# Layer norm moments of a fused adapter and attention kernel: epsilon as a third, empty group of the aggregation

## The chip, the cores and the metric

One core of one Trainium2 chip runs the whole program in one launch. The time is device microseconds of that core, as a median of several executions. One execution was recorded by the hardware profiler; its engines are named as the profile names them: PE (TensorE matmuls) and PEld (its weight loads), DVE (VectorE), ACT (ScalarE), POOL (GpSimd), SP (SyncE).

## What is computed

The input is 32 sequences of 32 tokens with 256 features (1024 tokens). Four layers follow each other: an adapter with a layer norm (layer 0), an attention with two MLPs (layer 1), and two more adapters with layer norms (layers 2 and 3). Each sequence has a role (0 to 2) that picks the adapter's weights. Cut to what matters here:

```python
# layers 0, 2, 3
h = gelu(x @ W_down[role] + b_down[role])            # 256 -> 128
y = x + h @ W_up[role] + b_up[role]                  # 128 -> 256
mean = mean(y, -1)
var = mean(square(y - mean), -1)
out = (y - mean) * rsqrt(var + 1e-5) * gamma[role] + beta[role]

# layer 1
attn = softmax(q @ k.T / 16) @ v @ Wp + bp
cms = gelu(attn @ cW1 + cb1) @ cW2 + cb2 + one_hot(code)
mod = gelu(concat(attn, cms) @ mW1 + mb1) @ mW2 + mb2
out = clip(x + cms + mod, 0, 1)
```

## The kernel before

The tokens are sorted by role into 8 windows of 128 tokens (4 sequences each). Windows 4 and 5 may mix two roles and go through two sets of weights each. An adapter layer treats one window at a time, in steps named in `plan` (L114): `load` brings the window's features to the partitions, `down` puts the residual into a PSUM bank and multiplies by the down weights (L713, L715, L720), ACT applies gelu (L914, L919), `up` multiplies by the up weights into the same bank (L735). The bank then holds y, tokens on the partitions, 256 features along the row.

Then comes the layer norm. DVE runs `moments` (L1218): `bn_stats` turns each row of 256 into six numbers (two groups, each with its count, its mean and its sum of squared differences; L1220), `bn_aggr` joins them into mean and variance (L1221), and a `tensor_scalar` adds epsilon to the variance (L1222). POOL raises the result to the power -0.5 (`rstd`, L1476). In layers 0 and 2 DVE subtracts the mean and multiplies by that power in one instruction (`center`, L1286), PE transposes the result (`turn`, L745), and ACT or, for windows 4 and 5, DVE applies gamma and beta (L930, L942, L1265, L1267). In layer 3 DVE subtracts the mean and multiplies by gamma first (`close`, L1304), which doesn't need the power, and multiplies by the power and adds beta later (`finish`, L1311). The rows then leave: windows 0 to 5 through an indirect DMA that POOL issues (L1491), windows 6 and 7 through DMAs of SP and ACT (L513).

There are 24 such layer norms: 16 in "lane A" (layers 0 and 2, tiles statsA, mvA, rstdA) and 8 in "lane B" (layer 3, statsB, mvB, rstdB), each with four slots that are used in turn.

The order on every engine is written out by hand: `plan` is one list of steps, each engine walks through it and runs its share of each step. Engines meet at semaphores. Within DVE, the helper `link` (L1025) lets an instruction raise a semaphore of DVE's own and makes DVE wait for it, so that the next instruction finds the result in memory. The first two instructions of `moments` are linked:

```python
link(dve.bn_stats(st[:, k, :], y))
link(dve.bn_aggr(mv[:, k, :], st[:, k, :]))
dve.tensor_scalar(var[:, k, 0:1], mv[:, k, 1:2], LN_EPS, None, ALU.add).then_inc(done, 1)
```

At the end of the plan the steps of window 7 stand in this order: down 3,7; up 3,7; finish 3,6; close 3,7; finish 3,7. So DVE runs moments of window 7, L1311 of window 6, L1304 and L1311 of window 7. POOL runs in that stretch: power of 5, store of 4, power of 6, store of 5, power of 7.

At the start POOL writes constants (L1421 to L1437) and raises the semaphore `constants` three times: after the small ones, after the identity matrix, after bu_rows is cleared. SP waits for the third before it loads the up biases (L568), the first large weight tile of the MLP (L540) and the adapter weights (L548, L551).

Of the kernel before, what the change touches and what calls it, by code (L numbers as in the profile page):

```python
# [16 lines left out]
F32 = mybir.dt.float32  # L17
# [3 lines left out]
ALU = mybir.AluOpType  # L21
# [3 lines left out]
P = 128  # L25
# [127 lines left out]
def build(nc, a, out):  # L153

    steps = plan()
    with ExitStack() as ctx:
# [110 lines left out]
        statsA = place("statsA", [P, YSLOTS, 6], F32)  # L267
        mvA = place("mvA", [P, YSLOTS, 2], F32)
        rstdA = place("rstdA", [P, YSLOTS, 2], F32)
        statsB = place("statsB", [P, YSLOTS, 6], F32)  # L270
        mvB = place("mvB", [P, YSLOTS, 2], F32)
        rstdB = place("rstdB", [P, YSLOTS, 2], F32)
# [749 lines left out]
        def _(dve):  # L1022
# [195 lines left out]
            def moments(y, st, mv, var, k, done):  # L1218

                link(dve.bn_stats(st[:, k, :], y))  # L1220
                link(dve.bn_aggr(mv[:, k, :], st[:, k, :]))  # L1221
                dve.tensor_scalar(var[:, k, 0:1], mv[:, k, 1:2], LN_EPS, None, ALU.add).then_inc(done, 1)  # L1222
# [46 lines left out]
            def up(layer, c):  # L1269
                if layer == 3:  # L1270
                    dve.wait_ge(upB_ps, c + 1)
                    moments(bank[chain_bank(3, c)][:, 0:D], statsB, mvB, rstdB, c % YSLOTS, varB_ready)
                else:
# [4 lines left out]
                    moments(y, statsA, mvA, rstdA, k, varA_ready)  # L1278

            def center(layer, c):  # L1280
# [5 lines left out]
                dve.tensor_scalar(yA[k][:, :], bank[chain_bank(layer, c)][:, 0:D], mvA[:, k, 0:1], rstdA[:, k, 1:2],  # L1286
# [8 lines left out]
            def close(layer, c):  # L1295
# [6 lines left out]
                if c >= YSLOTS:  # L1302
                    dve.wait_ge(out_done[k], 16 * (c // YSLOTS))
                dve.scalar_tensor_tensor(out=yB[k][:, :], in0=bank[chain_bank(3, c)][:, 0:D], scalar=mvB[:, k, 0:1],  # L1304
                                         in1=tables_of(c)[0], op0=ALU.subtract, op1=ALU.mult).then_inc(normB_ready, 1)

            def finish(layer, c):
# [3 lines left out]
                dve.scalar_tensor_tensor(out=yB[k][:, :], in0=yB[k][:, :], scalar=rstdB[:, k, 1:2],  # L1311
# [100 lines left out]
        def _(pool):  # L1412
# [20 lines left out]
            pool.memset(power[:, :], -0.5)  # L1433
            link(pool.memset(ident[:, :], 0.0))
# [38 lines left out]
            def rstd(var, k, ready, n, done):  # L1473

                pool.wait_ge(ready, n)
                pool.tensor_tensor(var[:, k, 1:2], var[:, k, 0:1], power[:, :], ALU.pow).then_inc(done, 1)  # L1476

            def up(layer, c):
                if layer == 3:
                    rstd(rstdB, c % YSLOTS, varB_ready, c + 1, rstdB_ready)  # L1480
                else:
                    i = lane_a(layer, c)
                    rstd(rstdA, i % YSLOTS, varA_ready, i + 1, rstdA_ready)
# [45 lines left out]
```

## Time and profile before

| What | Value |
|---|---|
| median of 3 runs | 201.69 us (201.48 to 202.1) |
| profiled execution, its own time | 201.33 us |
| profiled execution, span from first to last instruction | 199.5 us |
| PE busy | 181.7 us (91%) |
| DVE busy | 117.7 us (59%), 306 instructions |
| ACT busy | 80.1 us (40%) |
| POOL busy | 44.6 us (22%), 70 instructions |
| chain that ended last | PE 80%; DVE 8%; DMA 4%; ACT 3%; issue 2%; POOL 1% |
| mean granted TensorE clock | 0.990 |

Busy shares tell how full an engine is over the whole span. The chain is the sequence of work that ended last, followed back from the last instruction; its shares say on whose work the end waited. "issue" in it is time in which an engine waited for nothing that the profile shows. The profiled execution's time lies 1.8 us above its span (what stands before the first and behind the last recorded instruction), and 0.36 us under the median of the runs.

### The profile page before, as it was taken

To read this page: it belongs to the slowest core of one execution; us is meant where nothing else is said; L and a number is where in the kernel's file an instruction comes from. 1 tells how busy PE (TensorE), PEld (TensorE's weight loads), DVE (VectorE), ACT (ScalarE), POOL (GpSimd) and SP (SyncE) were. 2 spreads that over 40 slices of the span, in tenths; PEclk is the share of its full clock that TensorE was granted. 3 is DMA by queue.
4 is the path that set the end of the run, shared out by engine and by line. 5 is a ranking of instruction groups with operands and counts; after the bars stand their busy time and mean duration, and the time that the engine had idled before them with its cause. 6 is when DMAs were issued, how large, how long until landed. Compare 5 with 4: busy or idle time off the path is not lost.

```text
span 199.5 us, 3067 instructions
## 1 busy us (share of the span) xinstructions
PE 181.7 (91%) x1005; PEld 154.1 (77%) x1005; DVE 117.7 (59%) x306; ACT 80.1 (40%) x162; POOL 44.6 (22%) x70
## 2 busy tenths in 40 slices
PE   0489998989999999999999999999999999999960
PEld 0467886888978888778888888888889889997840
DVE  2998688699669615984183532032533185478782
ACT  0453464455597603682055444003445334211320
POOL 8287457100000005000060000000111041343271
PEclk9999999999999999999999999999999999999996
DMA  3777779981603030140000033000200230230002
GB/s 107 222 208 239 230 241 258 270 265 37 210 0 108 2 105 0 52 162 0 0 0 0 0 109 105 0 0 0 58 0 24 81 108 26 81 106 26 30 26 81
DMA packets 18586, 17.83 MB, mean 89 GB/s; under 512 B 2049, under 2 KB 16970, under 8 KB 18570
## 3 DMA queue, kind: packets, MB, share of 16 engines
q1 hardware_dynamic: 16696, 14.59, 24.5%
q0 software_dynamic: 1024, 2.37, 4.2%
q10 hardware_dynamic: 850, 0.67, 1.0%
q8 instruction: 8, 0.13, 0.3%
q14 instruction: 8, 0.07, 0.1%
HBM read 16.58 MB, written 1.05 MB: 88 GB/s over the span
## 4 chain that ended last, share of the span: by engine, by line
PE 80%; DVE 8%; DMA 4%; ACT 3%; issue 2%; POOL 1%; DVEq 0%; ACTq 0%
PE bank L616 19%; PE bank L618 19%; PE bank L617 19%; PE bank L720 6%; PE bank L735 6%; PE bank L713 3%; PE bank L786 2%; DMA x_tok<-in_x,from_row_i 2%; DMA role_col_i<-in_itok_B 2%; PE bank L745 1%; PE bank L715 1%; PE bank L678 1%; PE bank L775 1%; PE bank L691 1%; DVE cms_l L1387 1%
## 5 line engine op out<-in xcount | busy, mean ns | idle before, releaser
L1366 DVE TENSOR_TENSOR g_l<-g_full,g_h 128x512 fp32r<-128x512 f32 x32 | 21.7, 689 | 32.4 <-ACT g_h L1001 32.2
L998 ACT ACTIVATE g_full<-bank,vecs 128x512 f32<-128x512 f32 x32 | 22.1, 691 | 42.2 <-PE bank L618 39.3
L1476 POOL TENSOR_TENSOR rstdA<-rstdA,power 128x1 f32<-128x1 f32 x16 | 10.1, 633 | 65.0 <-DVE rstdA L1222 64.9
L1001 ACT ACTIVATE g_h<-bank,vecs 128x512 fp32r<-128x512 f32 x32 | 22.0, 686 | 0.0
L1503 POOL TENSOR_TENSOR x1T<-x1T,cms_full 128x512 f32<-128x512 f32 x4 | 6.0, 1496 | 57.8 <-DVE cms_full L1381 57.7
L616 PE MATMUL bank<-g_h,mw_h 128*128 128x256 f32 (+1 forms) x48 | 15.7, 328 | 0.0
L618 PE MATMUL bank<-g_h,mw_l 128*128 128x256 f32 (+1 forms) x48 | 15.3, 318 | 0.0
L617 PE MATMUL bank<-g_l,mw_h 128*128 128x256 f32 (+1 forms) x48 | 15.2, 318 | 0.0
L616 PE MATMUL bank<-ao_h,mw_h 128*128 128x512 f32 x32 | 13.2, 413 | 0.0
L616 PE MATMUL bank<-ao_h,cw_h 128*128 128x512 f32 x32 | 12.8, 400 | 0.2
L618 PE MATMUL bank<-ao_h,mw_l 128*128 128x512 f32 x32 | 12.5, 391 | 0.0
L617 PE MATMUL bank<-ao_l,cw_h 128*128 128x512 f32 x32 | 12.5, 390 | 0.0
L616 PE MATMUL bank<-cms_h,mw_h 128*128 128x512 f32 x32 | 12.5, 390 | 0.0
L618 PE MATMUL bank<-ao_h,cw_l 128*128 128x512 f32 x32 | 12.5, 390 | 0.0
L618 PE MATMUL bank<-cms_h,mw_l 128*128 128x512 f32 x32 | 12.5, 390 | 0.0
L617 PE MATMUL bank<-ao_l,mw_h 128*128 128x512 f32 x32 | 12.5, 390 | 0.0
L617 PE MATMUL bank<-g_l,cw_h 128*128 128x512 f32 x32 | 12.5, 389 | 0.0
L616 PE MATMUL bank<-g_h,cw_h 128*128 128x512 f32 x32 | 12.5, 389 | 0.0
L618 PE MATMUL bank<-g_h,cw_l 128*128 128x512 f32 x32 | 12.4, 389 | 0.0
L617 PE MATMUL bank<-cms_l,mw_h 128*128 128x512 f32 x32 | 12.4, 389 | 0.0
L1286 DVE TENSOR_SCALAR yA<-bank,mvA,rstdA 128x256 f32<-128x256 f32 x16 | 8.7, 541 | 3.6 <-POOL rstdA L1476 3.6
L1381 DVE TENSOR_TENSOR cms_full<-bank,target 128x512 f32<-128x512 f32 x4 | 2.8, 692 | 13.0 <-PE bank L618 13.0
(259 smaller groups left out, 439.4 us busy)
## 6 DMA issues: line engine op xcount, KB each, us to landing
stage<-in_L_cond_mW SPq DMA_DIRECT2D x6, 512.0 KB, 3.4
stage<-in_L_cond_cW SPq DMA_DIRECT2D x4, 512.0 KB, 6.4
wdA<-in_L_cond_W_down SPq DMA_DIRECT2D x14, 128.0 KB, 2.3
wuA<-in_L_cond_W_up SPq DMA_DIRECT2D x14, 128.0 KB, 3.0
wdB<-in_L_cond_W_down SPq DMA_DIRECT2D x12, 128.0 KB, 2.6
wuB<-in_L_cond_W_up SPq DMA_DIRECT2D x12, 128.0 KB, 3.6
wd_last<-in_L_cond_W_down SPq DMA_DIRECT2D x4, 128.0 KB, 2.5
wu_last<-in_L_cond_W_up SPq DMA_DIRECT2D x4, 128.0 KB, 2.3
```

The costliest lines, as they stand in the source:

```text
L616: pe.matmul(dst, w[0], x[0], start=first, stop=False)
L617: pe.matmul(dst, w[0], x[1], start=False, stop=False)
L618: return pe.matmul(dst, w[1], x[0], start=False, stop=last)
L713: pe.matmul(bank[b][:, m * P:(m + 1) * P], x[:, m, :], ident[:, :], start=(m == 0), stop=False, is_transpose=True, skip_group_check=True)
L720: mm = pe.matmul(bank[b][:, D + part * P:D + (part + 1) * P], wd[:, k, :], x[:, k, :], start=False, stop=(k == KD - 1), skip_group_check=True)
L735: mm = pe.matmul(dst, h[:, part, :], wu[:, :], start=False, stop=(part == len(turns) - 1), skip_group_check=True)
L998: act.activation(g_full[n % 2][:, 0:width], bank[b][:, 0:width], ACT.Gelu, bias=bias)
L1001: act.activation(g[0][:, j, 0:width], bank[b][:, 0:width], ACT.Gelu, bias=bias).then_inc(g_high, 1)
L1286: dve.tensor_scalar(yA[k][:, :], bank[chain_bank(layer, c)][:, 0:D], mvA[:, k, 0:1], rstdA[:, k, 1:2], ALU.subtract, ALU.mult).then_inc(no ...
L1366: dve.tensor_tensor(g[1][:, j, 0:width], g_full[n % 2][:, 0:width], g[0][:, j, 0:width].bitcast(F32), ALU.subtract).then_inc(g_ready, 1)
L1476: pool.tensor_tensor(var[:, k, 1:2], var[:, k, 0:1], power[:, :], ALU.pow).then_inc(done, 1)
L1503: pool.tensor_tensor(half, half, cms_full[:, m, :], ALU.add).then_inc(sum_ready, 1)
```

## The change

`bn_aggr` joins as many groups as it is given. The statistics tile gets nine numbers for a slot instead of six. The last three are a third group, written once at the start by POOL: its count and its mean are 0, its sum of squared differences is epsilon times 256. `bn_stats` writes the first six as before, `bn_aggr` reads all nine and divides by the total count of 256, so that its variance already holds epsilon. The `tensor_scalar` of L1222 goes, with the wait in front of it. POOL's power reads the variance from mv and writes its result beside it (a third column of mv); the tiles rstdA and rstdB go. Four small memsets are added on POOL at the start, between that of `power` and that of the identity matrix. DVE waits for `constants` to be 3 where slot 0 is used, and `close` waits for the semaphore that `bn_aggr` now raises (before, the link behind `bn_aggr` had seen to that). No other instruction is added, removed or reordered.

```diff
-        statsA = place("statsA", [P, YSLOTS, 6], F32)
-        mvA = place("mvA", [P, YSLOTS, 2], F32)
-        rstdA = place("rstdA", [P, YSLOTS, 2], F32)
+        statsA = place("statsA", [P, YSLOTS, 9], F32)
+        mvA = place("mvA", [P, YSLOTS, 3], F32)
...
-            def moments(y, st, mv, var, k, done):
-
-                link(dve.bn_stats(st[:, k, :], y))
-                link(dve.bn_aggr(mv[:, k, :], st[:, k, :]))
-                dve.tensor_scalar(var[:, k, 0:1], mv[:, k, 1:2], LN_EPS, None, ALU.add).then_inc(done, 1)
+            def moments(y, st, mv, k, done):
+
+                if k == 0:
+                    dve.wait_ge(constants, 3)
+                link(dve.bn_stats(st[:, k, 0:6], y))
+                dve.bn_aggr(mv[:, k, 0:2], st[:, k, :]).then_inc(done, 1)
...
-                dve.tensor_scalar(yA[k][:, :], bank[chain_bank(layer, c)][:, 0:D], mvA[:, k, 0:1], rstdA[:, k, 1:2],
+                dve.tensor_scalar(yA[k][:, :], bank[chain_bank(layer, c)][:, 0:D], mvA[:, k, 0:1], mvA[:, k, 2:3],
...
+                dve.wait_ge(varB_ready, c + 1)
                 dve.scalar_tensor_tensor(out=yB[k][:, :], in0=bank[chain_bank(3, c)][:, 0:D], scalar=mvB[:, k, 0:1],
                                          in1=tables_of(c)[0], op0=ALU.subtract, op1=ALU.mult).then_inc(normB_ready, 1)
...
             pool.memset(power[:, :], -0.5)
+            for st in (statsA, statsB):
+                pool.memset(st[:, :, 6:8], 0.0)
+                pool.memset(st[:, :, 8:9], LN_EPS * D)
             link(pool.memset(ident[:, :], 0.0))
...
-                pool.tensor_tensor(var[:, k, 1:2], var[:, k, 0:1], power[:, :], ALU.pow).then_inc(done, 1)
+                pool.tensor_tensor(mv[:, k, 2:3], mv[:, k, 1:2], power[:, :], ALU.pow).then_inc(done, 1)
```

## Rows read from the trace of the kernel before

**Rows 1.** Stretch from 133 us: busy time of each engine, PEclk, DMA share, GB/s
```profile
133.00:180.00 47.00, 47.00 (x298) 42.15 (x297) 21.91 (x61) 16.94 (x36) 8.32 (x12) 1.00 0.17 52
```

**Rows 2.** Single lines: duration ns min/median/max, first and last start, forms
```profile
L1221 DVE BATCH_NORM_AGGREGATE mvA<-statsA x16: 181/182/184, 18.6 to 186.2; 128x2 f32<-128x6 f32 x16
L1222 DVE TENSOR_SCALAR rstdA<-mvA x16: 153/154/155, 18.9 to 186.4; 128x1 f32<-128x1 f32 x16
L1476 POOL TENSOR_TENSOR rstdA<-rstdA,power x16: 547/560/848, 20.4 to 186.6; 128x1 f32<-128x1 f32 x16
```

**Rows 3.** Chain of waits from 180 us: start us, us, what
```profile
181.91 0.19 DVE mvA L1221
...
182.13 0.17 DVE rstdA L1222
...
182.37 0.85 POOL rstdA L1476
...
183.25 0.55 DVE yA L1286
```

**Rows 4.** Timeline at 182 us: start us, us, engine, line, what [idle before <-releaser]
```profile
182.29 0.49 DVE L1311 SCALAR_TENSOR_TENSOR yB<-yB,rstdB,table_beta 128x256 f32<-128x256 f32 x1
...
183.84 0.44 PE L745 MATMUL bank<-ident,yA 128*128 128x128 f32 x2 [0.22 <-DVE yA L1286]
```

**Rows 5.** Timeline of the tail from 190 us, same columns
```profile
190.72 0.74 POOL L1476 TENSOR_TENSOR rstdB<-rstdB,power 128x1 f32<-128x1 f32 x1 [0.60 <-DVE rstdB L1222]
...
193.63 0.43 DVE L1220 BATCH_NORM_STATS2 statsB<-bank 128x6 f32<-128x256 f32 x1 [0.54 <-PE bank L735]
193.68 1.03 POOL L1491 DMA_INDIRECT out<-yB,from_row_i  x1 [0.18 <-issue]
194.10 0.18 DVE L1221 BATCH_NORM_AGGREGATE mvB<-statsB 128x2 f32<-128x6 f32 x1
194.31 0.15 DVE L1222 TENSOR_SCALAR rstdB<-mvB 128x1 f32<-128x1 f32 x1
194.48 0.48 DVE L1311 SCALAR_TENSOR_TENSOR yB<-yB,rstdB,table_beta 128x256 f32<-128x256 f32 x1
194.74 0.65 POOL L1476 TENSOR_TENSOR rstdB<-rstdB,power 128x1 f32<-128x1 f32 x1
194.88 0.48 DVE L1304 SCALAR_TENSOR_TENSOR yB<-bank,mvB,table_gamma 128x256 f32<-128x256 f32 x1
...
195.55 0.48 DVE L1311 SCALAR_TENSOR_TENSOR yB<-yB,rstdB,table_beta 128x256 f32<-128x256 f32 x1 [0.19 <-POOL rstdB L1476]
```

**Rows 6.** Timeline from 38 to 44 us, softmax of the first half, same columns
```profile
38.20 0.15 DVE L1222 TENSOR_SCALAR rstdA<-mvA 128x1 f32<-128x1 f32 x1
...
39.92 1.28 ACT L969 ACT_TABLE_LOAD   x1
...
41.21 0.31 ACT L969 ACTIVATE weighed<-dots 128x128 f32<-128x128 f32 x1
...
41.56 0.29 DVE L1343 TENSOR_REDUCE total<-weighed 128x4 f32<-128x128 f32 x1
...
42.41 1.25 DVE L1353 STREAM_TRANSPOSE probs_T<-probs 32x128 f32<-32x128 f32 x4
...
43.01 0.58 ACT L950 COPY values_tok<-bank 128x512 f32<-128x512 f32 x1 [0.85 <-PE bank L618]
...
43.77 2.02 PE L786 MATMUL bank<-probs_T,values_tok 128*128 128x128 f32 x16 [0.80 <-ACT values_tok L950]
```

**Rows 7.** Timeline of the start, same columns
```profile
1.35 0.09 POOL L1430 MEMSET bounds<- 128x4 f32 x1
...
1.66 0.20 POOL L1434 MEMSET ident<- 128x128 f32 x1
...
5.23 0.40 SPq L540 DMA_DIRECT2D stage<-in_L_cond_cW  x1
...
9.59 1.24 POOL L1445 DMA_INDIRECT x_tok<-in_x,from_row_i  x1 [3.73 <-DVE from_row_i L1100]
```

More of the change, by code:

```diff
@@ L266, in build @@
         yB = [place(f"yB{i}", [P, D], F32) for i in range(YSLOTS)]
-        statsA = place("statsA", [P, YSLOTS, 6], F32)
-        mvA = place("mvA", [P, YSLOTS, 2], F32)
-        rstdA = place("rstdA", [P, YSLOTS, 2], F32)
-        statsB = place("statsB", [P, YSLOTS, 6], F32)
-        mvB = place("mvB", [P, YSLOTS, 2], F32)
-        rstdB = place("rstdB", [P, YSLOTS, 2], F32)
+        statsA = place("statsA", [P, YSLOTS, 9], F32)
+        mvA = place("mvA", [P, YSLOTS, 3], F32)
+        statsB = place("statsB", [P, YSLOTS, 9], F32)
+        mvB = place("mvB", [P, YSLOTS, 3], F32)
         table = {}
@@ L1271, in up @@
                     dve.wait_ge(upB_ps, c + 1)
-                    moments(bank[chain_bank(3, c)][:, 0:D], statsB, mvB, rstdB, c % YSLOTS, varB_ready)
+                    moments(bank[chain_bank(3, c)][:, 0:D], statsB, mvB, c % YSLOTS, varB_ready)
                 else:
@@ L1277, in up @@
                     dve.wait_ge(upA_ps, i + 1)
-                    moments(y, statsA, mvA, rstdA, k, varA_ready)
+                    moments(y, statsA, mvA, k, varA_ready)
             def center(layer, c):
@@ L1310, in finish @@
                 dve.wait_ge(normB_ready, c + 1)
-                dve.scalar_tensor_tensor(out=yB[k][:, :], in0=yB[k][:, :], scalar=rstdB[:, k, 1:2],
+                dve.scalar_tensor_tensor(out=yB[k][:, :], in0=yB[k][:, :], scalar=mvB[:, k, 2:3],
                                          in1=tables_of(c)[1], op0=ALU.mult, op1=ALU.add).then_inc(out_ready, 1)
@@ L1471, in fold_low, with rstd @@
                             ).then_inc(token_tables_in, 16)
-            def rstd(var, k, ready, n, done):
+            def rstd(mv, k, ready, n, done):
                 pool.wait_ge(ready, n)
-                pool.tensor_tensor(var[:, k, 1:2], var[:, k, 0:1], power[:, :], ALU.pow).then_inc(done, 1)
+                pool.tensor_tensor(mv[:, k, 2:3], mv[:, k, 1:2], power[:, :], ALU.pow).then_inc(done, 1)
             def up(layer, c):
                 if layer == 3:
-                    rstd(rstdB, c % YSLOTS, varB_ready, c + 1, rstdB_ready)
+                    rstd(mvB, c % YSLOTS, varB_ready, c + 1, rstdB_ready)
                 else:
                     i = lane_a(layer, c)
-                    rstd(rstdA, i % YSLOTS, varA_ready, i + 1, rstdA_ready)
+                    rstd(mvA, i % YSLOTS, varA_ready, i + 1, rstdA_ready)
             def finish(layer, c):
```

## Prediction

> **What bounds the kernel now.** I read the chain of waits first, then single lines for durations, then the timeline at each place where an epsilon addition (L1222) stands on the chain. Of 24 additions only three are on it: at 38.20, at 182.13 and at 194.31 us. The other 21 lie beside other work. The largest part of that cover shows in the stretches: from 133 to 180 us PE is busy for 47.00 of 47.00 us, while DVE has 21.91 us of work [rows 1]; whatever DVE saves there, PE doesn't notice. From 180 us on the chain leaves PE again and again [rows 3], and behind 193.6 us PE has nothing left to do. So the question is not what 24 instructions cost, but what three places are worth.
>
> **The unit.** In a norm that is on the chain, aggregation starts at 181.91, the addition at 182.13, and it takes 0.154 us [rows 2, 3]: POOL is released by something that ends at 182.28, and starts 0.09 us later. Without the addition it is released by the aggregation's own end, 181.91 + 0.18 = 182.09. One passage is therefore worth 0.19 us, not the 0.15 us of the instruction: the link between the two goes with it (0.04 us).
>
> The aggregation now reads nine numbers instead of six. The trace has no nine-number form. Lower bound: nothing. Upper bound: in proportion to the numbers, 0.18 x 3/6 = 0.09 us more. Between them, a one-element instruction takes 154 ns and the aggregation of two groups 182 ns, so 28 ns at most hang on the two groups, 14 ns on one [rows 2]. I take 0.01 us a passage, since a short DVE instruction here is nearly all fixed cost.
>
> Here a rule of the Trainium skill would size the unit otherwise. Page "VectorE: DVE Perf Modes", section "The TRN2 errata", gives an SBUF to SBUF instruction 58 cycles plus one for each element at 0.96 GHz, as an estimate 0.06 us for this addition. The sum over two passages would then be 0.12 us instead of 0.38. The row with 154 ns speaks against it, and I go by the row.
>
> **First place, 38.20 us: worth nothing.** DVE's centring of window 5 and PE's transposes behind it will come 0.19 us earlier. But next PE needs the softmax of the first half [rows 6]. ACT loads the exponential's table from 39.92 to 41.20, released by the scores, which don't depend on this norm; the exponential runs from 41.21 to 41.52, DVE's sum starts 0.04 us behind it at 41.56, and the transposes of the probabilities end at 43.66. PE starts the mix at 43.77. The profile puts this wait down to ACT's copy of the values, but that one ends at 43.59, 0.07 us ahead of the transposes. Of the 0.19 us nothing passes that table load: PE's idle time in front of L786 grows from 0.80 to about 1.0 us.
>
> **Second place, 182.13 us: -0.19 us.** The power runs from 182.37 to 183.21, which is 0.84 us against a median of 0.56 [rows 2, 3]. What stretches it is L1311 of window 3, with two SBUF operands, from 182.29 to 182.78 [rows 4]: the power ends 0.43 us behind it. In the changed kernel L1311 follows the aggregation as it followed the addition, so both move by the same 0.19 us and the stretch stays. Then centring (183.25) and PE's transposes (183.84) come 0.19 us earlier. PE had been idle for 0.22 us there [rows 4], so it is free. Behind that the chain is PE, ACT and DVE's mask in turn up to 193.6 us, with no instruction in it that the change touches, so the whole shift is carried on.
>
> **Third place, the tail: -0.21 us.** The moments of window 7 are released by PE at 193.63 [rows 5]. The last instruction, L1311 of window 7, needs two things: L1304, which ends at 195.36, and the power, which ends at 195.39.
> - By DVE: L1311 of window 6 started 0.17 us behind the addition's start (194.31 to 194.48). It will start 0.17 us behind the aggregation's (194.10 to 194.27): 0.21 us earlier. L1304 follows at its distance of 0.40 us. The wait for the variance that the change puts in front of L1304 is met long before, since L1311 of window 6 runs in between.
> - By POOL: the last power didn't wait for the addition. It started at 194.74 because POOL was issuing a store until 194.71. But POOL had been working through one queue since the power at 190.72, and that one did wait for an addition (0.60 us idle) [rows 5]. Two additions precede it in the tail (windows 4 and 5), so the queue starts at least 0.19 us earlier; and as in the second place the last power ends some 0.43 us behind L1311 of window 6 (194.96 to 195.39), which moves by 0.21.
> Both give 0.21 us.
>
> **The start.** Four memsets on POOL come before the identity. A small one takes 0.09 us, the large one of the identity 0.20 us [rows 7], so the four cost 0.36 to 0.8 us; I take 0.4, as they are small. They delay SP's loads of biases and of the MLP weights, the latter from 5.23 to about 5.6 us, and nothing else: POOL was idle for 3.73 us ahead of the gather at 9.59, which waits for DVE. I cost them at nothing. The waits for `constants` are long met; DVE's 21 covered additions give back DVE time, which ends as idle.
>
> **Sum.** -0.19 - 0.21 + 2 x 0.01 = -0.38 us. The profiled execution would take 201.33 - 0.38 = 200.95 us; its time lies 0.36 us under the median, from which I count: 201.69 - 0.38 = 201.31 us, or -0.19%. A measurement of this kernel tells about 0.3% (0.6 us) from no change, so my forecast is "no difference that can be told", with the gain there in the trace.
>
> **Rivals.**
> 1. The first place counts too. For: the profile names ACT's copy, which moves, as what ended PE's wait at 43.77. Against: the sum of the probabilities hangs on the exponential, and the end of the transposes on that. If it holds: another -0.19, 201.12 us.
> 2. The power slips in ahead of L1311 at 182 us and isn't stretched. It would then take 0.56 instead of 0.84 us: another -0.28, 201.03 us. It decides if POOL starts before DVE's next instruction; now DVE is ahead by 0.08 us (182.29 against 182.37), and it keeps that lead.
> 3. The tail is held by POOL's stores. Each takes some 1.03 us of POOL. If the queue doesn't move (a store waits on something else than the powers), the last power starts at 194.74 as before and the tail gives nothing: 201.69 - 0.18 = 201.51 us.
> 4. Slower: the added memsets push the load of the MLP weights into the gather of the first tokens, which starts at 9.59 us and which everything behind it waits for. For: that load is issued right behind the third `constants`, 4 us ahead of the gather. Against: the delay must reach past that distance minus the load's own transfer. It decides once the weights still move at 9.59; the price is at most the whole delay of 0.8 us: 201.31 + 0.8 = 202.11 us, slower than before. A second such case, an aggregation over an empty group that is dear, turns the sum round beyond 0.38 us for one; at the upper bound above (0.27 us) the sum is still -0.38 + 0.16 = -0.22 us, 201.47 us.
> 5. The change doesn't do what it says: the additions are gone from the program text, so only their replacement could fail to be shorter; that is the case just priced.
>
> **How the numbers follow.** Forecast 0.64; rival 1: 0.09; rival 2: 0.04; rival 3 and the dear aggregation together: 0.16; rival 4: 0.07. The predicted time is that of the forecast, 201.31 us. The three runs of before lie 0.6 us apart, so a median may be 0.2 us off either way. The range goes down to rival 2 less a part of that (200.95) and up past rival 3 and the bound of the aggregation with it (201.75). Faster by over 0.3% (under 201.08 us) happens in rival 2, half of rival 1, and a tenth of the rest by scatter: 0.17. Slower by over 0.3% (over 202.3 us) only where rival 4 and scatter come together, or where something happens that I don't see: 0.06. Within: 0.77.
>
> **What would show it.** The profile after should have: aggregations of 181 to 200 ns; POOL's power 0.09 us behind the end of the aggregation; PE's wait in front of L786 longer by about 0.2 us with the mix at the same time of day; the power at 182 us still near 0.84 us; PE's transposes near 183.65; the last L1311 near 195.15, all this if the first 44 us take the same time. The prediction is wrong if the mix starts 0.19 us earlier (rival 1), if the last power starts no earlier against window 7's moments than before (rival 3), or if the gather of tokens lands later (rival 4).

## The result, and the profile after

The changed kernel takes 200.88 us (median of 20 runs, 200.63 to 201.9), the kernel before 201.89 us beside it (20 runs, 201.28 to 203.03): ratio 0.9952, 95% interval 0.9937 to 0.9966, faster by 1.0 us. The forecast was a gain of 0.38 us. Three more copies of the changed kernel, each with runs of the kernel before beside it, gave 0.9982, 0.9965 and 0.9966, and a plain copy of the kernel before gave 1.0027 (1.0005 to 1.0049). So the first ratio lies at the far end of a scatter of some 0.3%. The mean of the four, 0.9966, or 0.7 us, is the better figure. The traces account for about 0.6 us up to the start of the last DVE instruction, and for 0.4 us up to the end of the span (below).

The profiled execution took 200.81 us, its span is 199.0 us. The stretch under other work, in the same columns as [rows 1]: PE is as full as before, and DVE has 1.04 us less to do there.

```profile
133.00:180.00 47.00, 47.00 (x297) 42.13 (x297) 20.87 (x52) 16.97 (x36) 8.27 (x12) 1.00 0.18 54
```

The aggregation and the power (duration ns min/median/max), for [rows 2]:

```profile
L1221 DVE BATCH_NORM_AGGREGATE mvA<-statsA x16: 195/196/199, 18.6 to 186.4; 128x2 f32<-128x9 f32 x16
```

```profile
L1479 POOL TENSOR_TENSOR mvA<-mvA,power x16: 547/566/855, 20.4 to 186.7; 128x1 f32<-128x1 f32 x16
```

The aggregation with the third group takes 196 ns where it took 182: 14 ns more, where 10 were assumed. The slowest power still takes 855 ns: such a power has not gone away, it has gone from 182 us. One of 0.85 us stands at 32.9 us in the kernel before and at 32.8 us in the changed one.

The timeline at 182 us, for [rows 3, 4]; columns are start us, us, engine, line, operation, tiles, and in brackets the idle time before it and what ended it:

```profile
181.86 0.20 DVE L1221 BATCH_NORM_AGGREGATE mvA<-statsA 128x2 f32<-128x9 f32 x1
...
182.15 0.57 POOL L1479 TENSOR_TENSOR mvA<-mvA,power 128x1 f32<-128x1 f32 x1 [3.04 <-DVE mvA L1221]
...
182.39 0.49 DVE L1311 SCALAR_TENSOR_TENSOR yB<-yB,mvB,table_beta 128x256 f32<-128x256 f32 x1 [0.33 <-issue]
...
182.79 0.54 DVE L1285 TENSOR_SCALAR yA<-bank,mvA 128x256 f32<-128x256 f32 x1
...
183.41 0.40 PE L743 MATMUL bank<-ident,yA 128*128 128x128 f32 x2
```

POOL is released by the aggregation, 0.09 us behind its end. L1311 did not follow the aggregation as it had followed the addition: it starts 0.24 us behind the power, with 0.33 us in front of it for which the profile names no release ("issue"). The power takes 0.57 us instead of 0.84. From the aggregation's start to PE's transposes there are 1.55 us; before it was 1.93 (181.91 to 183.84). PE's idle time of 0.22 us in front of them is gone.

The timeline of the tail, for [rows 5]:

```profile
193.09 1.03 POOL L1494 DMA_INDIRECT out<-yB,from_row_i  x1 [0.18 <-issue]
193.23 0.43 DVE L1220 BATCH_NORM_STATS2 statsB<-bank 128x6 f32<-128x256 f32 x1 [0.75 <-PE bank L733]
193.70 0.20 DVE L1221 BATCH_NORM_AGGREGATE mvB<-statsB 128x2 f32<-128x9 f32 x1
193.86 0.48 DVE L1311 SCALAR_TENSOR_TENSOR yB<-yB,mvB,table_beta 128x256 f32<-128x256 f32 x1
194.16 0.62 POOL L1479 TENSOR_TENSOR mvB<-mvB,power 128x1 f32<-128x1 f32 x1
194.27 0.48 DVE L1304 SCALAR_TENSOR_TENSOR yB<-bank,mvB,table_gamma 128x256 f32<-128x256 f32 x1
...
194.94 0.48 DVE L1311 SCALAR_TENSOR_TENSOR yB<-yB,mvB,table_beta 128x256 f32<-128x256 f32 x1 [0.19 <-POOL mvB L1479]
```

From the statistics of window 7 to the last L1311 there are 1.71 us, before 1.92 (193.63 to 195.55).

The timeline from 39 to 44 us, for [rows 6]: table load, exponential, transposes of the probabilities, copy of the values, mix:

```profile
39.84 1.28 ACT L967 ACT_TABLE_LOAD   x1
...
41.14 0.31 ACT L967 ACTIVATE weighed<-dots 128x128 f32<-128x128 f32 x1
...
42.34 1.25 DVE L1353 STREAM_TRANSPOSE probs_T<-probs 32x128 f32<-32x128 f32 x4
...
42.77 0.59 ACT L948 COPY values_tok<-bank 128x512 f32<-128x512 f32 x1 [0.70 <-PE bank L616]
...
43.70 2.02 PE L784 MATMUL bank<-probs_T,values_tok 128*128 128x128 f32 x16 [0.97 <-ACT values_tok L948]
```

PE's idle time in front of the mix grew from 0.80 to 0.97 us.

Of the start, for [rows 7]: the first added memset and the identity's, the load of the MLP weights, the first gather.

```profile
1.66 0.11 POOL L1435 MEMSET statsA<- 128x8 f32 x1
...
1.81 0.20 POOL L1437 MEMSET ident<- 128x128 f32 x1
...
5.40 0.40 SPq L538 DMA_DIRECT2D stage<-in_L_cond_cW  x1
...
9.54 1.24 POOL L1448 DMA_INDIRECT x_tok<-in_x,from_row_i  x1 [3.51 <-DVE from_row_i L1098]
```

**The stretches.** Splitting the path at events that both kernels have shows where the time went. "To the split" runs from the start of the first gelu to the start of DVE's cast of x (L1326), "split" from there to PE's first q/k product (L616, in the changed kernel L614), "182" from the aggregation at 182 us to the statistics of window 7, "tail" from there to the start of the last L1311, "total" from PE's first transpose of tokens to that start; all in us, one profiled execution each. From the q/k product to the mix it is 10.37 to 10.41 us in every kernel here, from the mix to the aggregation at 182 us 138.04 to 138.21 us.

| kernel | first tokens on PE | to the split | split | power at 182 | 182 | tail | total |
|---|---|---|---|---|---|---|---|
| before | 13.62 | 15.55 | 2.29 | 0.84 | 11.72 | 1.92 | 181.93 |
| changed | 13.59 | 15.62 | 2.15 | 0.57 | 11.37 | 1.71 | 181.35 |
| e_same, a copy of before | 14.97 | 15.46 | 2.27 | 0.84 | 11.72 | 1.92 | 181.76 |
| f_same, a copy of changed | 14.47 | 15.46 | 2.16 | 0.57 | 11.38 | 1.70 | 181.23 |
| h_same, a copy of changed | 13.44 | 15.62 | 2.16 | 0.57 | 11.36 | 1.71 | 181.38 |
| i_same, a copy of changed | 14.46 | 15.46 | 2.16 | 0.57 | 11.38 | 1.70 | 181.22 |

Two things stand in it. The gain of the change is the same from copy to copy: 0.12 us in the split, 0.35 at 182 us, 0.21 in the tail. And the moment at which the first tokens reach PE varies by 1.0 us between four executions of one and the same program, and by 1.35 us between two of the other. In the profiled executions it is by far the largest difference between copies; that the medians scatter for the same reason is likely and not shown. What varies with it is "to the split": 15.46 where the tokens come late, up to 0.16 us more where they come early.

One stretch lies behind the table's last event. From the start of the last L1311 to the end of the span it is 3.90, 3.90 and 3.95 us in the kernel before, in e_same and in f_memsets (the kernel before with the added memsets alone, see below), and 4.09, 4.17, 3.90 and 4.08 us in the four executions of the changed kernel. The last stores decide it, and it lies anywhere between 3.90 and 4.17 us in all kernels here but g_tail. Counted to the end of the span the traces therefore show 0.43 us less for the changed kernel, where they show 0.57 us to the last L1311.

### The profile page after: what moved, and what is told of

It is laid out like the page before. It is cut to its first block, busy times and chain, and to the rows that moved or that the text cites. A ratio compares the mean times of both kernels' runs of the same rounds, so it can differ in the third digit from the quotient of the medians.

```text
span 199.0 us, 3057 instructions
## 1 busy us (share of the span) xinstructions
PE 181.8 (91%) x1005; PEld 154.3 (78%) x1005; DVE 114.3 (57%) x282; ACT 80.3 (40%) x162; POOL 44.7 (22%) x74
## 4 chain that ended last, share of the span: by engine, by line
PE 84%; DVE 6%; DMA 4%; ACT 2%; issue 2%; DVEq 0%; ACTq 0%
PE bank L614 20%; PE bank L616 19%; PE bank L615 19%; PE bank L733 7%; PE bank L718 7%; PE bank L711 3%; PE bank L784 2%; DMA x_tok<-in_x,from_row_i 2%; DMA role_col_i<-in_itok_B 2%; PE bank L773 2%; PE bank L743 2%; PE bank L713 1%; PE bank L676 1%; PE bank L689 1%; DVE cms_l L1387 1%
## 5 line engine op out<-in xcount | busy, mean ns | idle before, releaser
L1366 DVE TENSOR_TENSOR g_l<-g_full,g_h 128x512 fp32r<-128x512 f32 x32 | 21.8, 690 | 33.2 <-ACT g_h L999 32.9
L1479 POOL TENSOR_TENSOR mvA<-mvA,power 128x1 f32<-128x1 f32 x16 | 9.9, 624 | 64.2 <-DVE mvA L1221 64.1
L614 PE MATMUL bank<-g_h,mw_h 128*128 128x256 f32 (+1 forms) x48 | 15.8, 328 | 0.0
L616 PE MATMUL bank<-g_h,mw_l 128*128 128x256 f32 (+1 forms) x48 | 15.3, 318 | 0.0
L614 PE MATMUL bank<-ao_h,mw_h 128*128 128x512 f32 x32 | 13.2, 413 | 0.0
L614 PE MATMUL bank<-ao_h,cw_h 128*128 128x512 f32 x32 | 12.8, 400 | 0.2
L616 PE MATMUL bank<-ao_h,mw_l 128*128 128x512 f32 x32 | 12.5, 391 | 0.0
L616 PE MATMUL bank<-cms_h,mw_l 128*128 128x512 f32 x32 | 12.5, 391 | 0.0
L616 PE MATMUL bank<-ao_h,cw_l 128*128 128x512 f32 x32 | 12.5, 390 | 0.0
L614 PE MATMUL bank<-cms_h,mw_h 128*128 128x512 f32 x32 | 12.5, 390 | 0.0
L614 PE MATMUL bank<-g_h,cw_h 128*128 128x512 f32 x32 | 12.4, 389 | 0.0
L616 PE MATMUL bank<-g_h,cw_l 128*128 128x512 f32 x32 | 12.4, 389 | 0.0
L1285 DVE TENSOR_SCALAR yA<-bank,mvA 128x256 f32<-128x256 f32 x16 | 8.5, 530 | 3.9 <-POOL mvA L1479 3.8
```

The lines of the kernel that those rows point to most:

```text
L614: pe.matmul(dst, w[0], x[0], start=first, stop=False)
L616: return pe.matmul(dst, w[1], x[0], start=False, stop=last)
L1366: dve.tensor_tensor(g[1][:, j, 0:width], g_full[n % 2][:, 0:width], g[0][:, j, 0:width].bitcast(F32), ALU.subtract).then_inc(g_ready, 1)
L1479: pool.tensor_tensor(mv[:, k, 2:3], mv[:, k, 1:2], power[:, :], ALU.pow).then_inc(done, 1)
```

## The experiments

**Is it the start, or the place in the order?** e_same is the kernel before once more. e_pad16 adds 16 one-element memsets to DVE in the changed kernel, one behind each low half of the hidden values in the first two MLP phases, so that DVE's instruction count up to 182 us comes near the one before. The two swaps set the centring of window 5 ahead of L1311 of window 3, in the kernel before and in the changed one.

```diff
 # e_pad16, on the changed kernel, in hidden()
+                if phase in (0, 1):
+                    for m in range(1):
+                        col = 1 * n + m
+                        dve.memset(pad[:, col:col + 1], 0.0)
 # e_swap_before and e_swap_after, in plan()
-        ("up", 2, 5), ("finish", 3, 3), ("center", 2, 5), ("down", 2, 6), ...
+        ("up", 2, 5), ("center", 2, 5), ("finish", 3, 3), ("down", 2, 6), ...
```

> The kernel before once more, as a second profile and a second set of times of the same program. Theory A (the 0.5 us between the two profiled executions, 201.33 and 200.81, is the change; the rest of the 1.0 us between the medians is scatter of the program before, whose 20 runs go from 201.28 to 203.03): median near the other's, the power at 182 us again stretched to 0.84 us, and somewhere a wait that differs from the first profile. Theory B (the first profile of before stands for a typical run): the profiled time is again within 0.1 us of 201.3 and the median of 20 runs was pulled up by single disturbances.

> The changed kernel with 16 one-column memsets added to DVE in its idle time of the first two hidden phases (80 to 130 us and before), which moves DVE's instruction stream back to about where it was. Theory 1 (a fetch of instructions on DVE, seen in the changed kernel as a packet of the instruction queue at 182.9 us and 0.33 us of DVE idle for nothing the profile shows ahead of L1311 of window 3, let POOL's power start first): the packet goes back to about 179 us, L1311 starts 0.17 us behind the aggregation again, the power at 182 us takes 0.84 us again, and the time is 0.15 to 0.3 us above the changed kernel's. Theory 2 (the changed waits themselves, not the fetch, delay L1311): power stays at 0.57 us, time within 0.1 us of the changed kernel's.

> The kernel before with two steps of the plan exchanged: center 2,5 ahead of finish 3,3, so that L1311 of window 3 no longer runs beside POOL's power at 182 us. Theory 1 (the two-operand instruction on DVE holds up POOL): power 0.56 instead of 0.84 us, centring 0.28 us earlier, PE's transposes earlier until PE itself is the bound (0.22 us), time -0.2 us against before. Theory 2 (the stretch has nothing to do with L1311): power still 0.84 us, no difference.

> The changed kernel with the same exchange. Theory 1: the stretch was already gone by the accident of the fetch, and PE is the bound there, so no difference to the changed kernel (within 0.1 us), about -1.0 us or -0.5% against before by medians, -0.5 us by profile. Theory 2 (it is something else): any other time.

Measured, against 201.94 us for the kernel before in this set: e_same 202.41 us, ratio 1.0027 (1.0005 to 1.0049); e_pad16 201.26, 0.9973 (0.9953 to 0.9994); e_swap_before 202.64, 1.0026 (1.0001 to 1.005); e_swap_after 201.59, 0.9999 (0.9981 to 1.0018). A copy differs from its own original by 0.27%, outside the interval's idea of the scatter, so ratios that close tell nothing here and the stretches must.

The timeline of e_pad16 at 182 us (its lines lie one lower):

```profile
182.22 0.20 DVE L1222 BATCH_NORM_AGGREGATE mvA<-statsA 128x2 f32<-128x9 f32 x1
182.38 0.48 DVE L1312 SCALAR_TENSOR_TENSOR yB<-yB,mvB,table_beta 128x256 f32<-128x256 f32 x1
...
182.51 0.79 POOL L1484 TENSOR_TENSOR mvA<-mvA,power 128x1 f32<-128x1 f32 x1 [3.04 <-DVE mvA L1222]
...
183.34 0.54 DVE L1286 TENSOR_SCALAR yA<-bank,mvA 128x256 f32<-128x256 f32 x1 [0.47 <-POOL mvA L1484]
```

This is what the prediction had assumed: L1311 starts 0.17 us behind the aggregation's start and 0.13 us ahead of the power, and the power is stretched. The stretch to window 7's statistics takes 11.51 us, a gain of 0.21 against 11.72 where 0.18 was forecast. The rest of the change's gain there, 0.14 us, is gone. So the place of instructions in DVE's stream made it: e_pad16 has the changed waits too, and L1311 isn't late.

A sign of instruction fetching stands close by. In the kernel before and in e_pad16 the records show one packet of instruction queue 14 between 178 and 182 us; in the changed kernel there is none there and one between 182.0 and 183.5. Adding 16 instructions to DVE alone moved that packet, so it is DVE's. The changed kernel's DMA view from 182.0 to 183.5 us, in 40 slices of 0.0375 us:

```profile
GB/s 0 0 0 0 0 0 0 0 0 0 0 0 0 0 0 0 0 0 0 0 0 0 0 0 0 0 218 0 0 0 0 0 0 0 0 0 0 0 0 0
...
q14 instruction: 1, 0.01, 2.2%
```

The packet starts in the 27th slice, at 182.98 us. DVE had stood idle from 182.06 us, the end of the aggregation, to 182.39, the start of L1311. So L1311 had started 0.59 us before the packet did, and this packet's arrival can't be what released it. In f_late, which starts 2.4 us later, it is the same again: 0.33 us of idle time ahead of L1311, which starts at 184.67, and the packet at 185.26 us. So hold and packet belong to one place of DVE's stream, the hold first. That the place decides is shown; what DVE waits for there is not.

The swaps made the power fast (0.57 us in both) and lost: 12.30 and 11.92 us in the column "182". Timeline of e_swap_before:

```profile
183.04 0.57 POOL L1476 TENSOR_TENSOR rstdA<-rstdA,power 128x1 f32<-128x1 f32 x1 [2.96 <-DVE rstdA L1222]
...
184.10 0.48 DVE L1311 SCALAR_TENSOR_TENSOR yB<-yB,rstdB,table_beta 128x256 f32<-128x256 f32 x1
...
185.38 1.03 POOL L1491 DMA_INDIRECT out<-yB,from_row_i  x1 [1.78 <-DVE yB L1311]
...
186.44 0.58 POOL L1476 TENSOR_TENSOR rstdA<-rstdA,power 128x1 f32<-128x1 f32 x1
```

POOL's store of window 3 waits for L1311. Now it comes at 185.38 and holds the next power until 186.44; in the kernel before that store went in between, at 183.59 to 184.62, and the next power ran from 184.65. A faster power was bought with a late store in front of the one behind.

**Which part does what?** f_memsets is the kernel before with only the four memsets (and the wider tiles). f_late is the changed kernel with the memsets moved behind the loads that POOL issues at the start. f_laneB has the changed moments in layer 3 only; in layers 0 and 2 the addition is back. f_same is the changed kernel again.

```diff
 # f_memsets, on the kernel before
+            for st in (statsA, statsB):
+                pool.memset(st[:, :, 6:8], 0.0)
+                pool.memset(st[:, :, 8:9], LN_EPS * D)
 # f_late, on the changed kernel: these lines stand ahead of gather(), and
-                    dve.wait_ge(constants, 3)
+                    dve.wait_ge(constants, 4)
 # f_laneB, on the changed kernel, in moments()
+                if st is statsA:
+                    link(dve.bn_aggr(mv[:, k, 0:2], st[:, k, 0:6]))
+                    dve.tensor_scalar(mv[:, k, 1:2], mv[:, k, 1:2], LN_EPS, None, ALU.add).then_inc(done, 1)
+                    return
```

> The kernel before with nothing of the change but the four memsets on POOL (into a third group that no aggregation reads). It asks where the 0.4 us come from that the medians show beyond the profiles. So far the time from the first tokens on PE to the last L1311 is the same to 0.1 us in every profile of one program, and what scatters is the start: the role ids land at 4.6 to 5.4 us, the first tokens 3.9 to 4.8 us behind their gather. Theory S (the memsets delay the loads of biases and weights by 0.17 us and so take them out of the way of the start's small transfers): median 0.3 to 0.5 us under before's with the same lowest time. Theory C (each built program has its own start-up scatter, whatever the memsets do; a second copy of before had already a median 0.47 us higher): median anywhere within 0.5 us of before's, and no pattern over the kernels with and without memsets.

> The changed kernel with the four memsets moved behind POOL's loads of the vectors (DVE then waits for constants to be 4), so that nothing at the start is delayed. Theory S: lowest time as the changed kernel's (200.6), median 0.3 to 0.5 us above it. Theory C: no pattern. In the profile both expect the same stretch from the first tokens to the last L1311 as in the changed kernel (181.35 us) if the fetch of DVE's instructions stays at 182.9 us.

> The changed kernel with lane A's addition of epsilon put back (linked behind an aggregation of six numbers), so that only the eight norms of layer 3 have the third group. Forecast's account: the moments at 182 us gain nothing (power stretched to 0.84 us, 11.7 us from that aggregation to the moments of window 7), the tail gains its 0.21 us whole (1.71 us from the moments of window 7 to the last L1311). If the tail's gain hung on the shift at 182 us, or POOL's stores held it, the tail would give 1.92 us as before.

> The changed kernel once more. Theory S: median within 0.15 us of the first set (200.88). Theory C: median up to 0.5 us off, lowest time within 0.15 us of 200.63. Both expect 181.35 us from the first tokens to the last L1311, power at 182 us of 0.57 us, and L1311 of window 3 late by 0.33 us again.

Measured, against 202.21 us: f_memsets 202.37, 1.0001 (0.9973 to 1.0028); f_late 201.83, 0.9979 (0.9954 to 1.0004); f_laneB 201.78, 0.9972 (0.9941 to 1.0004); f_same 201.79, 0.9982 (0.9949 to 1.0016). The idea that the memsets shift the start in a way that gains time fell: alone they give nothing, and their place makes no difference. Of the traces:

| kernel | first tokens on PE | to the split | split | power at 182 | 182 | tail | total |
|---|---|---|---|---|---|---|---|
| f_memsets | 14.54 | 15.47 | 2.28 | 0.84 | 11.74 | 1.92 | 181.93 |
| f_late | 16.02 | 15.47 | 2.16 | 0.57 | 11.36 | 1.71 | 181.19 |
| f_laneB | 13.66 | 15.82 | 2.22 | 0.84 | 11.74 | 1.71 | 182.03 |

f_laneB parts the two places: the tail's 0.21 us is there in full while the 182 us place reads as in the kernel before. Its total is no less than before, because "to the split" took 0.27 us more; that was not expected. The place is at 20 us. Timeline of f_laneB, then of f_same, whose tokens came 0.8 us later:

```profile
19.42 0.18 DVE L1222 BATCH_NORM_AGGREGATE mvA<-statsA 128x2 f32<-128x6 f32 x1
...
19.71 0.96 POOL L1452 DMA_INDIRECT x_tok<-in_x,from_row_i  x1 [0.30 <-issue]
...
20.69 1.11 POOL L1483 TENSOR_TENSOR mvA<-mvA,power 128x1 f32<-128x1 f32 x2
...
21.32 0.54 DVE L1289 TENSOR_SCALAR yA<-bank,mvA 128x256 f32<-128x256 f32 x1 [1.53 <-POOL mvA L1483]
```

```profile
19.46 0.96 POOL L1448 DMA_INDIRECT x_tok<-in_x,from_row_i  x1 [0.30 <-issue]
...
20.22 0.20 DVE L1221 BATCH_NORM_AGGREGATE mvA<-statsA 128x2 f32<-128x9 f32 x1
...
20.45 1.10 POOL L1479 TENSOR_TENSOR mvA<-mvA,power 128x1 f32<-128x1 f32 x2
...
21.07 0.54 DVE L1285 TENSOR_SCALAR yA<-bank,mvA 128x256 f32<-128x256 f32 x1 [0.65 <-POOL mvA L1479]
```

The power of this norm stands in POOL's queue behind the gather of a later window's tokens. In f_laneB the variance is there at 19.79 (the addition runs from 19.64) and the power waits for the gather's issue until 20.67; PE's next transpose waits 0.53 us (by its weight load) for the centring. In f_same the variance comes at 20.42, as the gather's issue ends. The kernel before, with its tokens at 13.62 us, has a wait of 0.18 us at this place. So early tokens can run into POOL's queue, and some of an early start is then lost here.

**The split, and the stretched power.** In the kernel before, DVE's split of x into halves (L1326) runs while POOL issues a load of a token table, and PE waits a little for it. Timeline before, then the changed kernel:

```profile
30.57 0.95 POOL L1468 DMA_INDIRECT token_beta<-in_L_cond_ln_b,token_role_i  x1 [0.30 <-issue]
...
31.11 0.92 DVE L1326 CAST x_h<-x1T 128x1024 fp32r<-128x1024 f32 x1 [0.54 <-ACT x1T L930]
...
33.40 0.47 PE L616 MATMUL bank<-x_h,wqk_h 128*128 128x512 f32 x1 [0.20 <-issue]
```

```profile
30.34 1.06 POOL L1471 DMA_INDIRECT token_beta<-in_L_cond_ln_b,token_role_i  x1 [0.30 <-issue]
...
31.14 0.80 DVE L1326 CAST x_h<-x1T 128x1024 fp32r<-128x1024 f32 x1 [0.55 <-ACT x1T L928]
...
33.29 0.47 PE L614 MATMUL bank<-x_h,wqk_h 128*128 128x512 f32 x1
```

Without the additions POOL's queue is 0.23 us earlier; the load overlaps less with the cast, and the cast takes 0.80 us instead of 0.92. PE's 0.20 us in front of q and k is gone. f_laneB lies between the two: there the load starts 0.61 us ahead of the cast, and the cast takes 0.86 us (before: 0.55 ahead, 0.92 us; changed: 0.79 ahead, 0.80 us). g_tables takes the loads out of that stretch in the kernel before. g_fin3 takes L1311 of window 3 away from the power at 182 us, in the kernel before; g_fin3_pad does so in e_pad16. g_tail, a candidate on the changed kernel, lets DVE finish window 6 ahead of window 7's moments, with POOL's stores of 4 and 5 one step later.

```diff
 # g_fin3, g_fin3_pad, in plan()
-        ("up", 2, 5), ("finish", 3, 3), ("center", 2, 5), ("down", 2, 6), ("down", 2, 7), ("up", 2, 6),
+        ("up", 2, 5), ("center", 2, 5), ("down", 2, 6), ("down", 2, 7), ("up", 2, 6), ("finish", 3, 3),
 # g_tables, on POOL
-            for name, *args in steps:
+            mine = [t for t in steps if t != ("fold_low", 1)]
+            mine.insert(mine.index(("scores", 0)) + 1, ("fold_low", 1))
+            for name, *args in mine:
 # g_tail, on DVE, then on POOL
+            mine = [t for t in steps if t != ("finish", 3, 6)]
+            mine.insert(mine.index(("close", 3, 6)) + 1, ("finish", 3, 6))
...
+            mine = [t for t in steps if t not in (("finish", 3, 4), ("finish", 3, 5))]
+            mine.insert(mine.index(("up", 3, 6)) + 1, ("finish", 3, 4))
+            mine.insert(mine.index(("up", 3, 7)) + 1, ("finish", 3, 5))
```

> The kernel before with POOL's four loads of token tables moved behind the mask of the first half's scores, out of the stretch in which DVE splits x into bf16 halves (L1326). Theory P (that cast takes 0.90 us instead of 0.80 because POOL issues an indirect DMA beside it, and PE's 0.2 us idle before q and k comes from there): cast about 0.80 us, no idle of 0.2 us before q and k, and about 17.6 us from the first gelu result to the q and k products where the kernel before has 17.84. Rival: the cast's 0.9 us has another reason, and all stay as in the kernel before.

> The kernel before with one step moved on every engine: the finish of window 3 in layer 3 stands behind the up step of window 6 in layer 2. No L1311 stands beside the power at 182 us any more. Theory A (the power at 182 us takes 0.84 us only because L1311 runs beside it, and its place in the order is worth the whole difference): power about 0.56 us, and from the aggregation of window 5 to the statistics of window 7 about 11.45 to 11.5 us where the kernel before has 11.72. Rival: the power is slow there for another reason, 0.84 us and 11.72 us, or the moved L1311 and store hold something later, over 11.72.

> The changed kernel with 16 one-element memsets on DVE (they bring the count of DVE's instructions back, as in e_pad16) and with the finish of window 3 moved as in g_fin3. Theory A: power about 0.56 us and 11.35 us from the aggregation of window 5 to the statistics of window 7, as in the changed kernel, although DVE's instruction fetch lies elsewhere (e_pad16: 0.79 and 11.51 us). Rival (something other than the order of L1311 and the power made the changed kernel quicker there): 11.5 us.

> A candidate on top of the changed kernel: DVE runs L1311 of window 6 right behind its L1304, before the moments of window 7, and POOL runs power 5, power 6, store 4, power 7, store 5. Theory (the tail waits for DVE's moments and the power of window 7, and the last power is stretched by the L1311 of window 6 beside it): without that L1311 in between, the last power takes about 0.56 us and L1304 of window 7 starts straight behind the aggregation; from the statistics of window 7 to the start of the last L1311 it takes about 1.46 us where the changed kernel has 1.70. Rival 3 of the prediction (POOL's stores hold the tail): 1.70 or more, because power 6 or power 7 now waits behind a store of 1.03 us. In the time: 0.1 to 0.25 us less than the changed kernel, which the medians can hardly tell.

Measured, against 201.54 us: g_tables 202.06, 1.0001 (0.9978 to 1.0025); g_fin3 201.63 and g_fin3_pad 201.13 (one run each); g_tail 202.23, 1.0022 (0.9992 to 1.0052).

Timeline of g_tables (it started late; its first tokens reach PE at 15.54):

```profile
32.96 0.69 DVE L1326 CAST x_h<-x1T 128x1024 fp32r<-128x1024 f32 x1 [0.55 <-ACT x1T L930]
...
35.01 0.47 PE L616 MATMUL bank<-x_h,wqk_h 128*128 128x512 f32 x1
```

The cast takes 0.69 us with no POOL load beside it (0.80 had been expected), PE's wait is gone, and the split takes 2.05 us, 0.24 less than in the kernel before; from the first gelu result to q and k it is 17.51 us. The mechanism is shown; the runs don't show the gain, and their scatter is wide enough to hide it.

g_fin3 missed. The power at 182 us is fast, but "182" takes 11.86 us instead of the 11.45 to 11.5 expected. Its timeline:

```profile
182.50 0.57 POOL L1476 TENSOR_TENSOR rstdA<-rstdA,power 128x1 f32<-128x1 f32 x1 [2.96 <-DVE rstdA L1222]
...
183.70 0.44 PE L745 MATMUL bank<-ident,yA 128*128 128x128 f32 x2
...
184.65 0.48 DVE L1311 SCALAR_TENSOR_TENSOR yB<-yB,rstdB,table_beta 128x256 f32<-128x256 f32 x1
184.71 0.82 POOL L1476 TENSOR_TENSOR rstdA<-rstdA,power 128x1 f32<-128x1 f32 x1 [1.65 <-DVE rstdA L1222]
...
185.05 0.42 DVE L1265 TENSOR_TENSOR zB<-bank,seq_vecs 128x256 f32<-128x256 f32 x1
```

PE's transposes come 1.66 us behind the aggregation, 0.27 us sooner than before. But L1311 now stands at 184.65 beside the next power, which takes 0.82 us, and DVE's scaling (L1265) behind it starts 3.01 us after the aggregation instead of 2.55 (181.91 to 184.46 before). The moved instruction takes the same 0.5 us of DVE and stretches a power wherever it stands. g_fin3_pad missed for the same reason: 11.66 us, where 11.35 had been expected.

g_tail's tail is 1.55 us, 0.15 less than the changed kernel (0.24 had been expected), and yet its ratio lies above those of all copies of the changed kernel:

```profile
192.41 1.04 POOL L1496 DMA_INDIRECT out<-yB,from_row_i  x1 [0.17 <-issue]
...
193.72 0.57 POOL L1481 TENSOR_TENSOR mvB<-mvB,power 128x1 f32<-128x1 f32 x1 [0.28 <-DVE mvB L1221]
...
194.48 1.03 POOL L1496 DMA_INDIRECT out<-yB,from_row_i  x1 [0.19 <-issue]
194.52 0.48 DVE L1311 SCALAR_TENSOR_TENSOR yB<-yB,mvB,table_beta 128x256 f32<-128x256 f32 x1 [0.19 <-DVE yB L1304]
```

From the last L1311 to the end of the span it takes 5.31 us, where all other kernels take 3.90 to 4.17. The store of window 5, issued at 194.48 instead of 193.09, has become what ends the kernel: it stands last in g_tail's chain of waits.

**Together, and repeated.** h_best is the changed kernel with both moves, g_tables' and g_fin3's. i_tab is the changed kernel with the later tables alone. h_same and i_same are copies of the changed kernel.

> The changed kernel with both moves that shortened a stretch when made alone: the finish of window 3 as in g_fin3, and the four token tables as in g_tables. If the stretches add up: about 17.5 us from the first gelu result to the q and k products (changed kernel 17.77), 11.35 us from the aggregation at 182 us to the statistics of window 7, 1.70 us in the tail; against the kernel before 0.3 + 0.35 + 0.2 = 0.85 us less between the first tokens on PE and the last L1311, a ratio near 0.996. Rival (the stretches are given back elsewhere, by a later store or a colliding DMA): the ratio of a copy of the changed kernel in the same job, or worse, with one other stretch longer by the same amount.

> The changed kernel once more. Theory from the stretches of the traces: its work is 0.6 us shorter than that of the kernel before, ratio near 0.997 (before: the first measurement gave 0.9952, the copy in the second job 0.9982). Rival (the gain is the 1.0 us of the first measurement): 0.995 again.

> The changed kernel with the four token tables loaded later, as in g_tables, and nothing else moved (h_best less the finish of window 3, which g_fin3 showed to be given back at 184.7 us, where L1311 then stands beside the next power). From the first gelu result to the q and k products 17.5 us (changed kernel 17.77), all other stretches as in the changed kernel, 11.36 us from the aggregation at 182 us to the statistics of window 7: from the first tokens on PE to the last L1311 181.1 us, 0.25 us less than the changed kernel and 0.8 us less than the kernel before. Rival: the loads collide with something later, or the store of window 3 moves and the fast power at 182 us is lost: 181.35 us or more.

> The changed kernel a third time, beside i_tab: a ratio near 0.997 to the kernel before, from 181.35 us against 181.9 us of work in the traces; i_tab is to be 0.001 below it if its stretch counts.

Measured, against 202.16 us: h_best 201.25, 0.9971 (0.994 to 1.0002), h_same 201.3, 0.9965 (0.9938 to 0.9992). Against 201.67 us: i_tab 201.1, 0.9973 (0.9956 to 0.999), i_same 201.07, 0.9966 (0.9952 to 0.9981).

| kernel | first tokens on PE | to the split | split | power at 182 | 182 | tail | total |
|---|---|---|---|---|---|---|---|
| h_best | 13.73 | 15.47 | 2.05 | 0.57 | 11.66 | 1.71 | 181.45 |
| i_tab | 14.10 | 15.46 | 2.05 | 0.57 | 11.36 | 1.71 | 181.10 |

h_best gains in the split and gives 0.3 us back at 182 us, as g_fin3 does. i_tab has the shortest total of all, 181.10 us as expected, 0.12 to 0.28 us under the copies of the changed kernel, but its ratio is no lower than that of the copy beside it. Its further gain exists in one trace and not in the runs.

## Why the prediction was wrong, and where it was right

- **The unit and the aggregation: right.** POOL is released 0.09 us behind the aggregation's end, a passage is worth 0.19 to 0.21 us, and the third group costs 14 ns where 10 were taken. The instruction's recorded 154 ns and its link were the right price.
- **First place, 38 us: right.** Between the q/k product and the mix nothing changed (10.37 and 10.40 us), and PE's wait grew to 0.97 us where 1.0 had been said. Rival 1 is out.
- **Second place, 182 us: the step that failed.** The prediction has "both move by the same 0.19 us and the stretch stays", and in rival 2 that DVE is ahead by 0.08 us "and it keeps that lead". It didn't: L1311 started 0.33 us late, POOL came first, and the stretch to window 7's statistics shortened by 0.35 us, not 0.18. The time of the power fell by 0.27 us, as rival 2 said, but only 0.16 us more arrived at the statistics. Counted from the aggregation's start, the power ends 0.44 us sooner, the centring starts 0.41 sooner (DVE is still busy with the late L1311), the transposes 0.38 and the statistics 0.35: a part of the gain is lost at every hand-over, which rival 2's 0.28 us left out. Rival 2 had been given 0.04. Its condition was named rightly, and the error was to treat a lead of 0.08 us as safe when it rests on when an instruction is issued. With the lead kept, in e_pad16, the place gives 0.21 us, so the forecast sum fits that order and the order was what it had wrong.
- **Tail: right.** 0.21 us forecast, 0.21 us in every kernel that has the change in layer 3 and the old order in the tail, f_laneB among them. Rival 3 is out as it stood; that POOL's stores lie close to the end is shown by g_tail.
- **The covered passages: one of them was not covered.** They were costed at nothing, and the cover that was shown is that of 133 to 180 us. In the first 33 us POOL issues gathers and table loads one behind the other, and it comes to them earlier when the variances come earlier. So 0.12 us came out of the cast beside POOL's load: a term of the sum that was missing.
- **The start: right in kind.** The memsets delayed the load of the weights by 0.17 us, not 0.4, since small memsets start 0.04 us apart and overlap in the records. Rival 4 is out: the gather starts 0.05 us earlier, not later.
- **The sum.** -0.38 us was forecast, and with it "no difference that can be told"; the first measurement lies beyond the 0.3% that the prediction set as that bound, the three copies lie 0.18, 0.35 and 0.34% under the kernel before. By stretches the traces show -0.12 - 0.35 - 0.21 = -0.68 us, and as the difference of the mean totals (181.87 over before, e_same and f_memsets; 181.30 over the four executions of the changed kernel) -0.57 us: 0.05 us of the difference lies in "to the split", where two of the four started early, and the rest in small shifts between the q/k product and 182 us. The end behind the last L1311 takes another 0.14 us back in these executions (mean 4.06 against 3.92 us), within its scatter, which leaves 0.43 us of the span. The four ratios have a mean of -0.7 us. What remains to the 1.0 us of the first measurement is, as far as copies can tell, scatter; the traces tie none of it to the change. So the failed step explains some 0.16 us and the missing term 0.12 us, and that the first measurement came out at 1.0 us is in good part chance. Why the first tokens come between 13.4 and 14.5 us in one and the same kernel stays open.

## What to carry to other kernels

Removing a short instruction from a chain is worth its recorded time plus its link, and only where no other engine's wait takes its place. But the order of two engines that slow each other and start within 0.1 us of each other is not kept by anything: price both orders and give them comparable chances, also for removals far upstream that only move an engine's instruction stream. And when a kernel is this full, judge a change of 0.3% by stretches between events that both traces have, beside a copy of each kernel, before believing a median.

## What the runs showed of the hardware

- **L1311 and the power.** With DVE first by 0.06 to 0.13 us, POOL's one-element power takes 0.79 to 0.84 us and ends 0.40 to 0.44 us behind L1311. With DVE first by 0.26 us, in the tail of the kernel before, it takes 0.65 us and ends 0.43 us behind L1311 too. With POOL first by 0.24 us, it takes 0.57 us, as it does with no L1311 beside it at all. L1311 takes 0.48 to 0.49 us in every case. The Trainium skill, page "SBUF — State Buffer", section "Who interferes with whom", says that issue order decides who blocks. By that rule, the traces agree for the power, which is held when it comes second and not when it comes first. They show no such hold for L1311, which comes second in the changed kernel and takes 0.49 us, no longer than elsewhere.
- **DVE held for 0.33 us at one place of its stream.** In the four executions of the changed kernel, and in f_late, g_tail and i_tab, "issue" of 0.33 us stands ahead of L1311 near 182 us; in the changed kernel, in f_late and in i_tab an instruction packet follows 0.58 or 0.59 us behind that L1311's start. The Trainium skill, page "Runtime: NRT & Kernel Launch", section "Instruction fetch mechanics", calls the cost of crossing from one block of an engine's instructions to the next mostly hidden. By that sentence, the traces agree in the kernel before, whose packet lies between 178 and 182 us: its stretch from the mix to the aggregation, 138.14 us, is no longer than the changed kernel's 138.16. They disagree in the changed kernel, with 0.33 us on DVE at one place, if the hold belongs to such a crossing, which the packet behind it suggests and does not show.
- **A cast beside POOL's indirect load.** The cast of 128x1024 takes 0.69 us alone and 0.80 to 0.93 us beside the issue of a load. The earlier the load starts ahead of it, the shorter the cast: 0.92 us at 0.55 us, 0.86 at 0.61, 0.80 at 0.79. The load takes 0.95 us in the first two cases and 1.06 in the third.
